# First-pass tiles spread over every step of an eight-part transformer kernel

## The chip, the cores and the metric

The kernel runs on one core of one Trainium2 chip. The metric is the device time of one execution in microseconds.

## The reference

The reference is a two-layer hybrid network on x of shape (4, 1024, 128): four attention parts, each followed by a mixture of experts, each with a layer norm ahead and a residual add behind. With 16 heads of 8 dimensions the four attentions are

```python
# 0: causal
scores = where(causal, q @ k.T / sqrt(8), -inf)
# 1: decay; decay_mask is a mix of two powers of the distance |t - s|
scores = (q @ k.T / sqrt(8)) * decay_mask
# 2: sparse; only 68 offsets n - s are allowed, each with a bias by head
scores = q @ k.T / sqrt(8) + pos_bias
# 3: causal, with rotary embeddings
out = softmax(scores) @ v
```

and the experts are eight two-layer networks per token, of which the router picks two; the second kind adds a shared expert. Everything is fp32.

## The kernel before, in words

**Steps.** Attention is cut into 64 steps: for each of the four layers, each batch row b (4) and each group g of four heads. STEPS lists them. Steps 0 to 15 are causal, 16 to 31 decay, 32 to 47 sparse, 48 to 63 causal with rotary embeddings. K0[n] is the number of score tiles ahead of step n, M0[n] that of its first-pass tiles.

**Two passes.** The softmax subtracts a row maximum, which has to be known before the exponentials. The **first pass** of a step computes q.k in tiles of 128 queries by up to 512 keys (`first_scores`, L715, on TensorE), and VectorE takes each tile's row maxima (`maxima`: L1438 and L1444 in causal layers, L1454 with a table in the others) into the buffer mx. `negate` (L1463) reduces mx to one negated maximum per query, TensorE turns it (`turn_maxima`, L723), ScalarE copies it to a row (`copy_row`, L1265), and SyncE stores that row into the operand QA of the step (`store_row`, L1052; for decay steps also into QF, L1060). The **second pass** computes scores with keys on the partitions, 128 keys by 512 queries (`second_scores`, L751, and L747 for far units of the decay layer). The stored row makes the product come out lowered by the maximum, except in near units of the decay layer: there VectorE first multiplies by the decay table tab_e (L1706), and a separate product adds the negated maximum (`lower_scores`, L767). Sparse steps get their bias from L1706 too (three heads of four) or from three table products (L759). ScalarE takes the exponential into Ex (L1411), and `values` (L734) multiplies it with V once per unit of four heads.

**Units.** A step's second pass is a list of units (query chunk I, key tile j), each of four tiles x = 0 to 3, one for each head: 12 units in causal and sparse steps, 16 in decay steps, where near and far ones alternate. p.UM is the unit before which all first-pass tiles of the next step are taken: 9 of 12, or 14 of 16.

**Order.** Each engine's queue is written out by hand, tile by tile, and runs in order. The first-pass tiles of step n + 1 are taken during step n: three (PRE) at its start, the others by `first_pass_ends` over the units 0 to UM - 1 in proportion to the columns (far units weigh three times), and none in the last units. On TensorE, tile k of a step issues in this order: the second-pass product of tile k + 2 (LAG); the first-pass tiles due in this tile; the lowering of tile k; at x = 2 the values of the unit before; then `ahead`, which issues further first-pass tiles if the ring has room; then the other layers' work. At a step's start TensorE waits for the next step's operands, issues three first-pass tiles, waits for this step's V and stored row (n_stored), and issues the products of tiles 0 and 1. On VectorE, tile k is: L1706 for tile k, then the first-pass tiles due, then the other work.

**Banks.** First-pass tiles and the other layers' products take turns in a ring of three PSUM banks (`ring_tile`, `ring_free`); `ring_time` keeps the tile in which each place is emptied, and `fits` in `ahead` asks whether an early tile would block a later one. Second-pass tiles use three more banks, so the product of tile k + 2 waits for the exponential of tile k - 1.

**Other work.** Projections, finishes, routing and experts of other batch rows are generators (`project_slots` and so on), of which `advance[k]` pieces are run in tile k on every engine. Some steps carry none (21 and 22), most carry 20 to 60.

**SyncE.** At tile 0 of step n it loads tab_e if the head group is new (L1043), the operands of step n + 2 (`load`, L994 and L997, twelve DMAs), and for decay steps the far operands. The tables tab_m for the maxima load up to three steps ahead; those of the first sparse steps (SPARSE0) load at tile 0 of step 31 (L1034), after the decay layer's last tile is taken. `store_row(n + 1)` stands at the first tile of unit UM + 1.

## Time and profile before

| | |
|---|---|
| median of 2 runs | 5097.8 us (5091.0 to 5104.59) |
| profiled execution | 5095.56 us |
| its span, first to last instruction | 5093.8 us |
| TensorE busy | 3585.6 us (70%) |
| VectorE busy | 2983.3 us (59%) |
| ScalarE busy | 2166.3 us (43%) |
| GpSimd busy | 1388.3 us (27%) |
| mean granted TensorE clock | 0.902 |

Busy is the time in which an engine executes something; the rest of its span it waits. PE is TensorE, DVE VectorE, ACT ScalarE, POOL GpSimd, SP SyncE. The decay layer runs from about 1224 to 2915 us, the sparse one to about 4054, and the last causal one to 4926; the rest is the last experts.

### The profile page before, as it was taken

The page shows a single profiled execution, that of the slowest core. Times are in us where ns is not written, and L with a number is a line of the kernel's source. Part 1 is how long each engine was busy: PE and PEld are TensorE (multiplying, and loading weights), DVE is VectorE, ACT ScalarE, POOL GpSimd, SP SyncE. Part 2 cuts the span into 40 slices and gives each one's busy share as a digit, 9 for nine tenths or more (in the row PEclk, how much of TensorE's full clock was granted, in tenths as well). Part 3 has the DMA queues.
Part 4 walks back from the last instruction along what each step waited for, and adds up shares of the span by engine and source line. Part 5 has one row for each costly group of instructions (what it writes and reads, how often), then busy time and mean ns, then how long its engine had stood idle before and what let it go on. Part 6 is the DMA issues. An engine that isn't in the chain of part 4 may idle for free. (4 is left out here: it accounts for less than half of the span.)

```text
span 5093.8 us, 63567 instructions
## 1 busy us (share of the span) xinstructions
PE 3585.6 (70%) x19458; PEld 1385.6 (27%) x19709; DVE 2983.3 (59%) x8980; ACT 2166.3 (43%) x4554; POOL 1388.3 (27%) x1061
## 2 busy tenths in 40 slices
PE   0277868685776667777776677767777787788884
PEld 0023323231221111222222132323323233333332
DVE  3166565555666666666665577676676644545531
ACT  0054636363443343443453353544434444355562
POOL 0010525252131000220121140313323245253355
PEclk9898979797898898998898898999989998899997
DMA  5512122224122212222112221222222221222211
GB/s 142 165 44 52 55 72 56 72 73 102 55 70 59 70 55 64 64 72 62 52 54 55 72 64 43 74 88 71 69 76 63 63 71 53 64 60 55 54 41 51
DMA packets 205183, 343.06 MB, mean 67 GB/s; under 512 B 37110, under 2 KB 108422, under 8 KB 204828
## 3 DMA queue, kind: packets, MB, share of 16 engines
q1 hardware_dynamic: 195040, 307.01, 21.7%
q10 hardware_dynamic: 9804, 31.98, 2.2%
q8 instruction: 158, 2.59, 0.2%
q14 instruction: 181, 1.48, 0.1%
HBM read 284.54 MB, written 85.65 MB: 73 GB/s over the span
## 5 line engine op out<-in xcount | busy, mean ns | idle before, releaser
L1411 ACT ACTIVATE Ex<-bank 128x512 f32<-128x512 f32 (+3 forms) x3328 | 1604.1, 526 | 1631.0 <-PE bank L767 646.1
L1454 DVE CUSTOM_DVE_ANT_0 waste<-bank,tab_m 128x512 bf16<-128x512 f32 (+3 forms) x1792 | 1081.7, 629 | 640.8 <-PE bank L715 610.4
L751 PE MATMUL bank<-QA,KA 128*128 128x512 bf16 (+4 forms) x2659 | 905.8, 357 | 456.4 <-ACT Ex L1411 433.8
L715 PE MATMUL bank<-KA,QA 126*128 126x512 bf16 (+3 forms) x3328 | 1058.2, 367 | 224.2 <-DVE mx L1444 54.0
L734 PE MATMUL bank<-Ex,V_sb 128*9 128x512 f32 (+3 forms) x6656 | 828.0, 572 | 50.1 <-ACT Ex L1411 37.7
L1798 POOL TENSOR_SCALAR common<-common 128x512 f32<-128x512 f32 x272 | 404.9, 1488 | 1449.9 <-ACT common L1378 1027.9
L1706 DVE TENSOR_TENSOR bank<-bank,tab_e 128x512 f32<-128x512 f32 (+1 forms) x1088 | 657.9, 623 | 139.1 <-PE bank L751 59.6
L1438 DVE CUSTOM_DVE_ANT_0 waste<-bank,upto 128x128 bf16<-128x128 f32 (+3 forms) x1024 | 456.6, 487 | 348.2 <-PE bank L715 343.3
L751 PEld LDWEIGHTS bank<-QA,KA 128*128 128x128 bf16 (+1 forms) x2816 | 281.1, 101 | 1026.2 <-ACT Ex L1411 864.0
L715 PEld LDWEIGHTS bank<-KA,QA 126*128 126x128 bf16 x3328 | 307.9, 100 | 898.1 <-DVE mx L1454 248.2
L1444 DVE TENSOR_REDUCE mx<-bank 128x1 f32<-128x512 f32 x512 | 332.2, 685 | 140.6 <-PE bank L715 139.0
L1810 POOL TENSOR_TENSOR common<-common 128x512 f32<-128x512 f32 x272 | 344.6, 1267 | 51.2 <-PE bank L885 32.1
L747 PE MATMUL bank<-QF,KF 97*128 97x512 bf16 x512 | 211.9, 415 | 205.9 <-ACT Ex L1411 198.7
L1818 POOL TENSOR_TENSOR common<-common 128x512 f32<-128x512 f32 x272 | 345.2, 1269 | 21.7 <-DMA common<-wt_d 0.6
L867 PE MATMUL bank<-xT,w_up 128*128 128x512 f32 x576 | 322.8, 644 | 14.7 <-DVE mx L1454 7.6
L885 PE MATMUL bank<-w_down,common 128*128 128x128 f32 x2176 | 302.5, 283 | 33.3 <-POOL common L1818 33.3
L885 PEld LDWEIGHTS bank<-w_down,common 128*128 128x128 f32 x2176 | 284.1, 196 | 94.5 <-POOL common L1818 53.5
L767 PE MATMUL bank<-QA,pick 128*128 128x512 bf16 x418 | 179.8, 430 | 153.4 <-DVE bank L1706 152.2
L754 PE MATMUL bank<-ident_b,upto 128*128 128x128 bf16 x1024 | 225.0, 226 | 4.4 <-issue 2.8
L1724 POOL TENSOR_SCALAR variance<-meanvar 128x8 f32<-128x8 f32 x32 | 7.6, 238 | 781.2 <-DVE meanvar L1481 781.2
L1750 POOL TENSOR_TENSOR common<-common,split 128x512 f32<-128x512 f32 x64 | 75.6, 1182 | 497.9 <-ACT split L1306 229.7
L1372 ACT ACTIVATE common<-bank 128x512 f32<-128x512 f32 x144 | 86.0, 597 | 270.9 <-PE bank L867 244.5
(145 smaller groups left out, 2872.9 us busy)
## 6 DMA issues: line engine op xcount, KB each, us to landing
common<-wt_d SPq DMA_DIRECT2D x272, 256.0 KB, 3.3
q_d<-split SPq DMA_DIRECT2D x192, 96.0 KB, 1.9
k_d<-split SPq DMA_DIRECT2D x192, 96.0 KB, 1.9
tab_e<-decay_t SPq DMA_DIRECT2D x32, 512.0 KB, 5.8
tab_m<-decayb_t SPq DMA_DIRECT2D x32, 480.0 KB, 5.0
QA<-q_d SPq DMA_DIRECT2D x128, 96.0 KB
KA<-k_d SPq DMA_DIRECT2D x128, 96.0 KB
KF<-k_d SPq DMA_DIRECT2D x192, 64.0 KB, 3.2
```

The lines of the kernel that those rows point to most:

```text
L715: nc.tensor.matmul(dst[:, 0:width], QA[n % 3][0:MAX_ROW, hd % 2, i * P:(i + 1) * P], KA[n % 3][0:MAX_ROW, hd, m * CH:m * CH + width], star ...
L734: ins = nc.tensor.matmul(bank[O_BANK][32 * hd:32 * hd + VW, q0:CH], V_sb[:, b, g, j, hd * VW:(hd + 1) * VW], Ex[:, (U0[n] + u) % 2, hd, 0: ...
L751: ins = nc.tensor.matmul(dst, KA[n % 3][rows, hd, j * P:(j + 1) * P], QA[n % 3][rows, hd % 2, I * CH + q0:(I + 1) * CH], start=True, stop= ...
L885: ins = nc.tensor.matmul(bank[Y_BANK][:, k * P:(k + 1) * P], h[item % 2][:, k * P:(k + 1) * P], w_down[:, e, :], start=bool(first and shar ...
L1411: nc.scalar.activation(Ex[:, (U0[n] + u) % 2, hd, 0:CH - q0], score_bank(n, u, x)[:, 0:CH - q0], ACT.Exp).then_inc(exped.sem, 1)
L1438: nc.vector.tensor_tensor_reduce(out=waste[:, s % 2, 0:width], in0=src, in1=upto[:, CH - width:CH], scale=1.0, scalar=NEG * 1e8, op0=ALU.a ...
L1444: nc.vector.tensor_reduce(mx[:, hd, i, m:m + 1], src, AX.X, ALU.max).then_inc(m_taken.sem, 1)
L1454: nc.vector.tensor_tensor_reduce(out=waste[:, s % 2, 0:width], in0=src, in1=tab_m[:, c0:c0 + width], scale=1.0, scalar=NEG * 1e8, op0=ALU. ...
L1706: nc.vector.tensor_tensor(s, s, tab_e[:, hd, c0:c0 + CH - q0], ALU.mult if p.full else ALU.add).then_inc(biased.sem, 1)
L1798: nc.gpsimd.tensor_scalar(poly[q % 2], poly[q % 2], 1.0, None, ALU.add).then_inc(ex_raised.sem, 1)
L1810: nc.gpsimd.tensor_tensor(h[item % 2], poly[q % 2], xh[q % 2], ALU.mult).then_inc(ex_gated.sem, 1)
L1818: nc.gpsimd.tensor_tensor(h[item % 2], h[item % 2], Wb[item % 3], ALU.mult).then_inc(ex_weighted.sem, 1)
```

## The change

The first-pass tiles of all steps form one row, FIRST. `spread_first` lays those of step n over the tiles from unit UM of step n - 2 to unit UM - 1 of step n - 1, so that no tile is without; weights are the columns, times three for far units and two for the sparse head that has its bias from TensorE. TAKEN[k] is how many are taken by tile k, TAKEN_IN the tile in which each is taken. Because the maxima of step n + 1 start before those of step n are all used up, mx has two halves. In TensorE's queue the order within tile k becomes: first-pass tiles due, lowering of tile k, product of tile k + 2, values, `ahead`. The product of tile k + 2 may belong to the next step, and the waits for its stored row or far operands come with it. The wait for V stays at the step's first tile, as does that of decay steps for the stored row. SyncE loads the first sparse tables at unit UM of step 30 instead of tile 0 of step 31. `negate` clears part of mx at the end of each of the last two decay steps.

```diff
-                mx = sb("mx", [P, GH, TPB, 2], where=mem)
+                mx = sb("mx", [P, 2, GH, TPB, 2], where=mem)
...
-                PRE = 3
-
-                def first_pass_ends(n):
...
+                FIRST = [(n, s) for n in range(N) for s in range(PLAN[n].NP)]
+
+                def spread_first():
+                    weight = []
+                    for p in PLAN:
+                        weight += [(CH - q0) * (3 if p.far[u] else 2 if p.adds and x == GH - 1 else 1)
+                                   for u, (I, j, q0) in enumerate(p.units) for x in range(GH)]
+                    taken = [M0[1]] * K0[N]
+                    for n in range(1, N):
+                        a = K0[n - 2] + GH * PLAN[n - 2].UM if n > 1 else 0
+                        z = K0[n - 1] + GH * PLAN[n - 1].UM
+                        sizes = [part[3] for part in PLAN[n].parts]
+                        done = 0
+                        for k in range(a, z):
+                            due = sum(weight[a:k + 1]) * sum(sizes) / sum(weight[a:z])
+                            while done < len(sizes) and sum(sizes[:done + 1]) <= due + 1e-6:
+                                done += 1
+                            taken[k] = M0[n] + done
+                        assert done == len(sizes)
+                        for k in range(z, K0[N]):
+                            taken[k] = M0[n + 1]
+                    return taken
+
+                TAKEN = spread_first()
...
-                    def first_scores(n, some):
-                        p = PLAN[n]
-                        for s in some:
-                            hd, i, m, width = p.parts[s]
+                    def first_scores(some):
+                        for tile in some:
+                            n, s = FIRST[tile]
+                            hd, i, m, width = PLAN[n].parts[s]
+                            if s == 0:
+                                pe.wait_ge(*ready[n % 3](16 * NLOAD * (n // 3 + 1)))
...
-                            for m in range(k, PLAN[n].U * GH):
-                                new = [2 * (K0[n] + m)] * (m > k and max(0, taken_by(n, m) - have))
+                            for m in range(k, min(k + 40, K0[N])):
+                                new = [2 * m] * (m > k and max(0, TAKEN[m] - have))
                                 have += len(new)
-                                for time in new + [2 * (K0[n] + m) + 1] * side_tiles(n, m):
+                                for time in new + [2 * m] * (m in ROW_AT) + [2 * m + 1] * side_tiles(m):
...
+                    def second_ahead(k):
+                        if k >= len(UNITS):
+                            return
+                        n, u, x = UNITS[k]
+                        p = PLAN[n]
+                        if u == 0 and x == 0 and not p.full:
+                            pe.wait_ge(*n_stored(16 * 2 * (n + 1)))
+                        if p.far[u]:
...
+                        second_scores(n, u, x)
+
+                    for k in range(LAG):
+                        second_ahead(k)
+                    for k, (n, u, x) in enumerate(UNITS):
...
-                            if k + LAG < len(units):
-                                second_scores(n, *units[k + LAG])
-                            if more:
-                                first_scores(n + 1, range(issued, taken_by(n, k)))
-                                issued = max(issued, taken_by(n, k))
-                            if p.full and not p.far[u]:
-                                lower_scores(n, u, x)
...
+                        first_scores(range(issued, TAKEN[k]))
+                        issued = max(issued, TAKEN[k])
+                        if p.full and not p.far[u]:
+                            lower_scores(n, u, x)
+                        second_ahead(k + LAG)
...
-                                    if epochs[e][0] - 1 == n and e == SPARSE0:
-                                        load_tab_m(e, range(GH))
+                            if u == p.UM and x == 0 and epochs[SPARSE0][0] - 2 == n:
+                                load_tab_m(SPARSE0, range(GH))
...
-                        if n + 1 < N and PLAN[n].full and not PLAN[n + 1].full:
+                        if n + 2 < N and PLAN[n].full and not PLAN[n + 2].full:
                             v.wait_ge(*n_ready(n + 1))
-                            nc.vector.memset(mx[:, :, 0:TPC, 1], NEG * 1e8).then_inc(mx_cleared.sem, 1)
-                            v.wait_ge(*mx_cleared(1))
+                            nc.vector.memset(mx[:, n % 2, :, 0:TPC, 1], NEG * 1e8).then_inc(mx_cleared.sem, 1)
...
```

## Rows read from the trace of the kernel before

**Rows 1.** The page, busy us of each engine, share of the span, instructions.

```profile
PE 3585.6 (70%) x19458; PEld 1385.6 (27%) x19709; DVE 2983.3 (59%) x8980; ACT 2166.3 (43%) x4554; POOL 1388.3 (27%) x1061
```

**Rows 2.** The page's groups: busy, mean ns | idle before, releaser.

```profile
L1454 DVE CUSTOM_DVE_ANT_0 waste<-bank,tab_m 128x512 bf16<-128x512 f32 (+3 forms) x1792 | 1081.7, 629 | 640.8 <-PE bank L715 610.4
...
L1438 DVE CUSTOM_DVE_ANT_0 waste<-bank,upto 128x128 bf16<-128x128 f32 (+3 forms) x1024 | 456.6, 487 | 348.2 <-PE bank L715 343.3
...
L1444 DVE TENSOR_REDUCE mx<-bank 128x1 f32<-128x512 f32 x512 | 332.2, 685 | 140.6 <-PE bank L715 139.0
```

**Rows 3.** The table of waits, whole span: us in total, times, longest us.

```profile
ACT Ex L1411 <- PE bank L767: 646.1, 403, 21.6
DVE waste L1454 <- PE bank L715: 610.4, 496, 11.2
...
DVE waste L1438 <- PE bank L715: 343.3, 208, 17.3
...
PE bank L767 <- DVE bank L1706: 152.2, 94, 19.5
...
DVE mx L1444 <- PE bank L715: 139.0, 135, 3.3
```

**Rows 4.** Window table: length, busy (x) of PE, PEld, DVE, ACT, POOL, clock, DMA, GB/s.

```profile
1779.80:1868.40 88.60, 59.59 (x285) 13.94 (x289) 60.35 (x161) 35.87 (x68) 0.00 (x0) 0.96 0.18 56
1842.10:1852.90 10.80, 7.11 (x36) 1.55 (x34) 8.35 (x25) 4.33 (x8) 0.00 (x0) 1.00 0.00 0
1852.90:1868.40 15.50, 8.13 (x32) 1.76 (x34) 3.98 (x10) 4.49 (x10) 0.00 (x0) 0.79 0.26 94
2169.00:2272.20 103.20, 76.96 (x370) 25.97 (x375) 66.27 (x170) 47.74 (x88) 28.14 (x21) 0.95 0.21 63
```

**Rows 5.** Timeline of a near unit in step 22: start us, duration us, instruction [idle before].

```profile
1882.35 0.69 DVE L1706 TENSOR_TENSOR bank<-bank,tab_e 128x512 f32<-128x512 f32 x1
...
1882.95 0.68 DVE L1454 CUSTOM_DVE_ANT_0 waste<-bank,tab_m 128x512 bf16<-128x512 f32 x1
1883.08 0.60 ACT L1411 ACTIVATE Ex<-bank 128x512 f32<-128x512 f32 x1 [0.70 <-PE bank L767]
...
1883.82 0.38 PE L747 MATMUL bank<-QF,KF 97*128 97x512 bf16 x1 [0.56 <-ACT Ex L1411]
1884.03 0.38 PE L767 MATMUL bank<-QA,pick 128*128 128x512 bf16 x1
...
1884.34 1.04 PE L734 MATMUL bank<-Ex,V_sb 128*9 128x512 f32 x8
1884.45 0.60 ACT L1411 ACTIVATE Ex<-bank 128x512 f32<-128x512 f32 x1 [0.78 <-PE bank L767]
```

**Rows 6.** Window table: causal step 1, sparse step 33, the border of steps 30 and 31.

```profile
313.40:351.70 38.30, 30.82 (x208) 12.55 (x208) 29.20 (x101) 19.18 (x53) 4.21 (x4) 1.00 0.21 54
351.70:359.40 7.70, 5.96 (x40) 1.59 (x41) 0.29 (x3) 6.35 (x14) 0.00 (x0) 1.00 0.23 54
2980.30:3028.20 47.90, 38.98 (x234) 17.33 (x237) 37.96 (x124) 23.92 (x53) 19.07 (x15) 0.96 0.17 52
3028.20:3042.50 14.30, 11.38 (x70) 4.85 (x69) 9.16 (x18) 8.81 (x18) 8.55 (x7) 1.00 0.23 76
2796.70:2819.00 22.30, 2.85 (x17) 0.90 (x10) 2.90 (x9) 0.75 (x3) 0.00 (x0) 0.58 0.48 149
```

**Rows 7.** Timeline of ScalarE at the border of causal steps 1 and 2.

```profile
354.07 0.27 ACT L1265 ACTIVATE nrow<-bank 32x128 bf16<-32x128 f32 x1 [0.27 <-PE bank L723]
...
359.44 1.08 ACT L1411 ACTIVATE Ex<-bank 128x512 f32<-128x512 f32 x2 [0.60 <-PE bank L754]
```

**Rows 8.** The line of the row's store, L1052: from issue to landing.

```profile
DMA to landing us min/median/max: 1.6/1.7/5.5
```

**Rows 9.** Timeline of VectorE at the border of steps 30 and 31.

```profile
2816.11 0.29 DVE L1454 CUSTOM_DVE_ANT_0 waste<-bank,tab_m 128x128 bf16<-128x128 f32 x1 [25.95 <-DMA tab_m<-biasr_t]
```

**Rows 10.** The line of the maxima's table loads, L1034: from issue to landing.

```profile
DMA to landing us min/median/max: 2.7/4.5/8.7
```

More of the change, by code:

```diff
@@ new lines, in _ @@
+                        if x == VALUES_AT:
+                            if u > 0:
+                                values(n, u - 1)
+                            elif n > 0:
+                                values(n - 1, PLAN[n - 1].U - 1)
+                        issued = ahead(k, issued)
+                        if n + 1 < N and x == GH - 1 and u == p.UM:
+                            turn_maxima(n + 1)
+                        now[0] += 1
+                        for i in range(advance[k]):
+                            next(slots)
@@ L1428, in _, with maxima @@
                 def _(v):
-                    def maxima(n, some):
-                        p = PLAN[n]
-                        for s in some:
+                    def maxima(some):
+                        for tile in some:
+                            n, s = FIRST[tile]
+                            p = PLAN[n]
                             hd, i, m, width = p.parts[s]
@@ L1687, in _ @@
                         next(slots)
-                    maxima(0, range(PLAN[0].NP))
+                    maxima(range(M0[1]))
                     negate(0)
```

104 lines of the change are left out of this document (31 added, 73 removed).

## The prediction, made before the change was run

> **What bounds the kernel now.** The busy line of the page comes first: TensorE 70%, VectorE 59%, ScalarE 43% [rows 1]. No engine is full, so the time lies in waits between in-order queues. The costliest groups show whose work the change moves: the VectorE instructions L1454, L1438 and L1444, which take the row maxima of the first-pass products L715 [rows 2].
>
> The table of waits gives the reason [rows 3]. VectorE stands 610.4 + 343.3 + 139.0 = 1093 us waiting for first-pass products: TensorE has them in its queue, but behind something else. ScalarE stands 646.1 us waiting for the lowering product L767, the matmul that subtracts the row maximum in the decay layer.
>
> A stretch of decay steps with no other layer's work shows both [rows 4]. Step 21 takes 88.6 us. A middle pair of key units (one near, one far) takes 10.8 us, VectorE busy 8.35 of it. The last pair takes 15.5 us with VectorE busy 3.98: the old plan stops the first-pass tiles before it. The timeline of one near unit gives the order [rows 5]: an exponential runs 1883.08 to 1883.68, product L747 for two tiles on starts at 1883.82, lowering L767 only then at 1884.03, and the next exponential at 1884.45. That lowering's own input had been ready since about 1883.04 (0.69 us of L1706 from 1882.35). It stands behind a product that needs the exponential before it.
>
> The window table of a quiet causal and of a loaded sparse step shows the uneven row [rows 6]: VectorE is busy 29.20 of 38.30 us in the first nine units and 0.29 of 7.70 in the last three; in the sparse step 37.96 of 47.90, then 9.16 of 14.30.
>
> **The change, part by part.** The profiled execution is 5095.6 us (span 5093.8), 2.2 under the median of 5097.8. I sum against 5095.6.
>
> **Decay layer, 16 steps: even tiles and lowering first.** Fed, VectorE starts the next instruction 0.60 us after the last [rows 5], so a pair of units owes 12 x 0.60 for 4 of L1706 and 8 tiles, and 0.1 for the small read of each result they don't hide: 7.3 us. With lowering ahead of the product two tiles on, the next exponential waits for its own lowering alone. The remaining loop spans three tiles: L1706 0.69, 0.2 to the lowering and 0.38 in it, exponential 0.60, 0.14 to the next product and 0.38 in it [rows 5], or 2.4 us against 3 x 0.9 us of VectorE work. So VectorE becomes the limit. I add 0.9 us a pair for the values product L734, which holds TensorE for 1.04 us twice a pair, partly behind tiles already issued: 8.2 us instead of 10.8. Eight pairs are 65.6; the row of negated maxima must still be copied, stored and landed at the border, and I leave 3 us: 68.6 for 88.6. That is 20 us for each of the 2 quiet steps. A loaded one (103.2 us, TensorE 76.96 and VectorE 66.27 busy) has both queues near three quarters and the other layer's waits in both; I take half, 10 us, for 14 steps. Bounds: nothing, because those waits may stay, and 20. Sum 40 + 140 = **180 us**.
>
> **Causal layers, 32 steps.** First-pass VectorE work is (456.6 + 332.2)/32 = 24.7 us a step [rows 2]. The last three units hold 3 x 512 of the 9 x 512 columns, so a third, 8.2 us, leaves the first nine. Bounds for the gain: 0, if other waits set those units, and 8.2, if the tail hides all. VectorE waits for L1438's and L1444's products 482 us [rows 3], 15 a step, so tiles are not what fills those units, and the tail is 82% full on ScalarE (6.35 of 7.70, [rows 6]) and will grow. That is nearer the low end: I take 2.5. Times 31 steps (the last has no successor): **77 us**.
>
> **Sparse layer, 16 steps.** Its tiles have the causal ones' widths, so 24.7 us a step again and a third, 8.2, moves. VectorE is 79% busy in the first nine units, so here tiles do set the pace: I take 4.4, between 0 and 8.2. Sum **70 us**.
>
> **Products over the border.** A causal step's first exponential starts 0.60 us after the last one ends [rows 7]; with two score tiles already issued that goes. In exchange the wait for the stored row moves two tiles earlier, and everything in TensorE's queue stands behind it. The row is copied at 354.07, its store lands 1.7 us (median) after issue [rows 8], and the border comes 5.4 us after the copy, of which two tiles are about 1: enough cover. If SyncE is late the price is two tiles, about 1 us a border. I take 0.5 gained for 47 borders, bounds -1.0 to +0.6: **24 us**.
>
> **The sparse tables.** They now load one step earlier, ahead of a border's operand and far loads in SyncE's queue. Before, VectorE stood 25.95 us for the first of them [rows 9] and the stretch from the last exponential to the next lasted 22.3 [rows 6]. The landing takes 4.5 us in the median, 2.7 to 8.7 [rows 10], and VectorE needs the table at once, so some 6 stay: **16 us**. Should the move put the row's store behind those loads, 2 to 3 us of issue is the cost.
>
> **At nothing:** the doubled maxima and a few clears (one small memset each); operand waits of the first tile, since load(n) is issued 36 tiles, some 35 us, before its first use, and its twelve DMAs are unchanged. Without that cover the cost is one landing, 1.7 us as in [rows 8].
>
> **A strict order that speaks against it.** The rows show lowering waits on VectorE that now hold nothing urgent: 152.2 us in 94 times [rows 3]. After the change the product two tiles on stands behind them. By the Trainium skill, "PSUM — Partial Sum Buffer", Engine vs sequencer instructions, matmuls start and complete in program order, so nothing can overtake a blocked lowering. The trace agrees: the product L747 always follows its wait. By that rule in full, 152 us of gain would be lost and the sum would be 215 instead of 367; I take none of it off, as ScalarE cannot use the later product before the lowered one.
>
> Sum 180 + 77 + 70 + 24 + 16 = 367; 5095.6 - 367 = 4728.6, say **4730 us**.
>
> **Rivals.**
> - *The order chokes TensorE (slower).* Mandatory tiles and lowerings stand ahead of the products; when their buffer or L1706 is late, ScalarE starves. Price: each of the 3328 tiles' products can be held by a tile whose buffer VectorE still has, up to its 0.60 a piece [rows 5]; at 0.10 a product, one in six, that is 333 us, and TensorE's 152.2 us of waits of L767 on L1706 [rows 3] are paid by ScalarE too: 485, against the 367 gained: 5095.6 + 118 = 5214. It decides once each such wait passes the 0.9 us that two issued tiles cover. For it: such waits last up to 19.5 us. Against: VectorE's tiles thin out, so buffers free sooner. Chance 0.07.
> - *Other layers' chains hold the steps.* Most steps carry finish, route, experts or projections, whose waits stay. Then only quiet steps gain: 2 x 20, some six causal x 5, the table 16, and a quarter of the 140: 121 us, 4975. Chance 0.27, half of it within 2%.
> - *VectorE's waits nearly vanish everywhere.* Decay 16 x 18, causal 31 x 5, sparse 16 x 6, border and table 40: 579 us, 4517. For it: 1093 us of waits. Chance 0.15.
> - *The row opens in name only:* tiles wait for operands not landed, so they bunch as before. Then lowering alone gains 3 x 0.3 us in 8 units of 16 steps, 115 us, and the table: 4965. Chance 0.05.
>
> **The numbers.** The likeliest case, all parts at about my terms, has 0.46, its own range 4600 to 4860. About 2% (102 us) is what a measurement of this kernel tells from no change. Faster by over 2% (below 4996): 0.46 + 0.15 + 0.05 + over half of 0.27 is 0.80; within 0.13; slower 0.07. For 8 in 10 the range runs from 4530, just above the case of vanished waits, to 5010, into the second rival.
>
> **What would show it.** Lowering: ScalarE's wait on L767 falls from 646 to under 350, and near exponentials start about 0.9 us apart rather than 1.37. Even tiles: VectorE's waits on L715 fall from 1093 to under 700, its busy share rises above 62%, and in the last pair of a quiet decay step it is busy over 6 us, the step 66 to 75. Border: no gap before the first exponential of a causal step. Table: VectorE's wait for it under 8 us. Wrong: if quiet decay steps stay above 80 us, if TensorE's waits on L1706 pass 400 us, or if new waits for the stored row appear on the products.

## The result, and the profile after

The changed kernel takes 4926.1 us in the median of two runs (4925.3 and 4926.8) against 5097.8 before. The ratio is 0.966, with a 95% interval of 0.961 to 0.972. The change is faster by 172 us or 3.4%, which is inside the forecast range and on the forecast side, but less than half of the 367 us that the sum gave. It is outside the 4600 to 4860 us that the forecast gave its likeliest case.

The page of the changed kernel comes first, as before: the busy line [rows 1] and the groups that answer to [rows 2]. In the new numbering L719 is the first-pass product, L738 the values product, L751 and L755 are the products two tiles on (far and other units), L771 is the lowering, L1415 the exponential, L1443, L1449 and L1459 are the maxima, and L1709 is VectorE's decay factor.

```profile
span 4925.0 us, 63597 instructions
PE 3495.7 (71%) x19454; PEld 1390.4 (28%) x19709; DVE 2989.9 (61%) x8981; ACT 2165.1 (44%) x4554; POOL 1385.9 (28%) x1061
L1459 DVE CUSTOM_DVE_ANT_0 waste<-bank,tab_m 128x512 bf16<-128x512 f32 (+3 forms) x1792 | 1083.4, 628 | 492.0 <-PE bank L719 488.7
L738 PE MATMUL bank<-Ex,V_sb 128*9 128x512 f32 (+3 forms) x6656 | 803.9, 557 | 59.4 <-ACT Ex L1415 49.0
L1443 DVE CUSTOM_DVE_ANT_0 waste<-bank,upto 128x128 bf16<-128x128 f32 (+3 forms) x1024 | 467.5, 487 | 322.6 <-PE bank L719 316.9
L1449 DVE TENSOR_REDUCE mx<-bank 128x1 f32<-128x512 f32 x512 | 333.4, 683 | 218.3 <-PE bank L719 217.6
```

VectorE's, ScalarE's and GpSimd's busy times are those of before within 1%. TensorE's is 90 us less, at a mean granted clock of 0.911 against 0.902; a clock 1% higher is worth some 35 us of its 3586 busy ones, an estimate, and the rest was not followed. The clock is not what made the kernel faster: the fourth experiment takes the same time at 0.905 to 0.909. No engine does less work, so the gain is idle time, all of it on VectorE, ScalarE and GpSimd, and the table of waits says which (us in total, times, longest):

```profile
ACT Ex L1415 <- PE bank L771: 512.2, 327, 7.3
DVE waste L1459 <- PE bank L719: 488.7, 503, 4.6
DVE waste L1443 <- PE bank L719: 316.9, 285, 15.9
DVE mx L1449 <- PE bank L719: 217.6, 149, 5.9
PE bank L771 <- DVE bank L1709: 194.1, 181, 6.3
DVE waste L1459 <- DMA tab_m<-biasr_t: 1.1, 1, 1.1
ACT Ex L1415 <- remote: 189.5, 73, 12.7
```

Against [rows 3], ScalarE's wait on the lowering fell by 134 us, from 646.1 to 512.2. These two numbers can be compared with each other, but neither is the whole wait. Both traces hold only 418 of the 512 lowerings (x418 in their groups), and a wait for one whose record is missing is put down to "remote", or, on TensorE, to the next product. Before, that line was

```profile
ACT Ex L1411 <- remote: 183.2, 77, 7.9
```

The kernel with less GpSimd work below changes nothing in these layers, its trace has all 512, and it has no such line:

```profile
ACT Ex L1415 <- PE bank L771: 699.8, 397, 12.1
```

So the whole wait is about 512.2 + 189.5 = 702 us, and was about 829. VectorE's waits on first-pass products hardly fell: 488.7 + 316.9 + 217.6 = 1023 us against 1093. In the decay and sparse layers (L1459) they lost 122 us, but the plain reduction L1449 of the causal layers waits 79 us longer. The stall of 25.95 us for the sparse table [rows 9] is 1.1 us.

The window table of the changed kernel takes the stretches of [rows 4] and [rows 6], bounded by exponentials again: quiet decay step 21; a middle pair and the last pair of quiet step 22; loaded step 25; causal step 1, first nine units and last three; sparse step 33 likewise; last exponential of step 30 to the first of 31.

```profile
1739.82:1822.03 82.21, 58.48 (x285) 14.65 (x289) 60.22 (x160) 35.86 (x68) 0.00 (x0) 0.96 0.20 62
1846.30:1855.70 9.40, 7.03 (x37) 1.77 (x37) 7.51 (x22) 4.33 (x8) 0.00 (x0) 1.00 0.01 2
1894.20:1903.80 9.60, 7.27 (x39) 1.86 (x38) 7.59 (x22) 4.42 (x9) 0.00 (x0) 1.00 0.01 2
2102.80:2195.00 92.20, 70.76 (x371) 26.08 (x376) 65.53 (x169) 47.28 (x89) 28.14 (x21) 1.00 0.24 70
323.95:356.63 32.68, 26.74 (x196) 11.47 (x196) 23.24 (x80) 18.83 (x52) 4.22 (x4) 1.00 0.24 61
356.63:366.72 10.09, 9.00 (x52) 2.57 (x54) 8.18 (x31) 6.56 (x15) 0.00 (x0) 1.00 0.18 41
2847.60:2888.10 40.50, 33.84 (x224) 16.12 (x225) 31.30 (x98) 23.92 (x55) 19.16 (x15) 1.00 0.22 64
2888.10:2906.90 18.80, 14.91 (x81) 5.70 (x81) 14.55 (x42) 8.98 (x18) 9.02 (x7) 1.00 0.17 60
2683.20:2685.70 2.50, 2.50 (x15) 0.56 (x14) 2.41 (x8) 0.66 (x3) 0.00 (x0) 1.00 0.10 35
```

The tiles are even now in the decay layer: the last pair holds VectorE for 7.59 us, before 3.98. The last three causal units hold it for 8.18 us (0.29), and the first nine for 23.24 (29.20). But what the first nine units gain, the last three partly take back: the causal step goes from 38.3 + 7.7 = 46.0 us to 32.7 + 10.1 = 42.8, the sparse one from 62.2 to 59.3.

Summed over the layers, from the first exponential of a stage to that of the next, in one profiled execution each (us):

| stage | before | after | forecast gain | gain |
|---|---|---|---|---|
| ahead of the first exponential | 265.7 | 273.4 | | -7.7 |
| causal, steps 0 to 15 | 958.5 | 948.9 | | 9.6 |
| decay, steps 16 to 29 | 1464.7 | 1363.2 | | 101.5 |
| decay, step 30 with its border | 129.9 | 100.1 | | 29.8 |
| decay, step 31 | 96.5 | 98.4 | | -1.9 |
| sparse, steps 32 to 47 | 1138.9 | 1107.5 | 70 | 31.4 |
| causal, steps 48 to 62 | 871.6 | 865.0 | | 6.6 |
| all decay steps | 1691.1 | 1561.7 | 180 + 16 | 129.4 |
| all causal steps | 1830.1 | 1813.9 | 77 | 16.2 |

The stretch ahead of the first exponential, which no edit below aims at, read 257 to 280 us over the kernels below, and a profiled execution can lie 15 us off its kernel's median (the first experiment's does). So a stage's difference under 10 us is not read alone. The 24 us that the forecast gave to the borders belong to the causal and sparse rows and stand in none. Of the 195 us that failed to come, some 67 are missing in the decay rows, 61 in the causal ones, 39 in the sparse one, and the 24 at the borders.

### The profile page after: what moved, and what is told of

The parts are those of the page before. It is cut to its first block and busy times, and to the rows that moved or that the text cites. A ratio compares the mean times of both kernels' runs of the same rounds, so it can differ in the third digit from the quotient of the medians.

```text
span 4925.0 us, 63597 instructions
## 1 busy us (share of the span) xinstructions
PE 3495.7 (71%) x19454; PEld 1390.4 (28%) x19709; DVE 2989.9 (61%) x8981; ACT 2165.1 (44%) x4554; POOL 1385.9 (28%) x1061
## 5 line engine op out<-in xcount | busy, mean ns | idle before, releaser
L1415 ACT ACTIVATE Ex<-bank 128x512 f32<-128x512 f32 (+3 forms) x3328 | 1604.8, 526 | 1427.2 <-PE bank L771 512.2
L1459 DVE CUSTOM_DVE_ANT_0 waste<-bank,tab_m 128x512 bf16<-128x512 f32 (+3 forms) x1792 | 1083.4, 628 | 492.0 <-PE bank L719 488.7
L755 PE MATMUL bank<-QA,KA 128*128 128x512 bf16 (+4 forms) x2663 | 928.6, 355 | 437.1 <-ACT Ex L1415 344.8
L719 PE MATMUL bank<-KA,QA 126*128 126x512 bf16 (+3 forms) x3328 | 1077.5, 363 | 190.1 <-DVE mx L1449 55.6
L738 PE MATMUL bank<-Ex,V_sb 128*9 128x512 f32 (+3 forms) x6656 | 803.9, 557 | 59.4 <-ACT Ex L1415 49.0
L1709 DVE TENSOR_TENSOR bank<-bank,tab_e 128x512 f32<-128x512 f32 (+1 forms) x1088 | 653.5, 622 | 114.0 <-DMA tab_e<-decay_t 45.2
L1443 DVE CUSTOM_DVE_ANT_0 waste<-bank,upto 128x128 bf16<-128x128 f32 (+3 forms) x1024 | 467.5, 487 | 322.6 <-PE bank L719 316.9
L719 PEld LDWEIGHTS bank<-KA,QA 126*128 126x128 bf16 x3328 | 305.4, 100 | 997.2 <-DVE mx L1459 284.9
L755 PEld LDWEIGHTS bank<-QA,KA 128*128 128x128 bf16 (+1 forms) x2816 | 282.3, 101 | 839.4 <-ACT Ex L1415 674.6
L1449 DVE TENSOR_REDUCE mx<-bank 128x1 f32<-128x512 f32 x512 | 333.4, 683 | 218.3 <-PE bank L719 217.6
L771 PE MATMUL bank<-QA,pick 128*128 128x512 bf16 x418 | 176.3, 422 | 194.7 <-DVE bank L1709 194.1
L751 PE MATMUL bank<-QF,KF 97*128 97x512 bf16 x512 | 204.3, 399 | 109.9 <-ACT Ex L1415 101.9
L1376 ACT ACTIVATE common<-bank 128x512 f32<-128x512 f32 x144 | 86.0, 597 | 273.4 <-PE bank L871 246.6
```

Of the source, the lines that this page charges most:

```text
L719: nc.tensor.matmul(dst[:, 0:width], QA[n % 3][0:MAX_ROW, hd % 2, i * P:(i + 1) * P], KA[n % 3][0:MAX_ROW, hd, m * CH:m * CH + width], star ...
L738: ins = nc.tensor.matmul(bank[O_BANK][32 * hd:32 * hd + VW, q0:CH], V_sb[:, b, g, j, hd * VW:(hd + 1) * VW], Ex[:, (U0[n] + u) % 2, hd, 0: ...
L755: ins = nc.tensor.matmul(dst, KA[n % 3][rows, hd, j * P:(j + 1) * P], QA[n % 3][rows, hd % 2, I * CH + q0:(I + 1) * CH], start=True, stop= ...
L1415: nc.scalar.activation(Ex[:, (U0[n] + u) % 2, hd, 0:CH - q0], score_bank(n, u, x)[:, 0:CH - q0], ACT.Exp).then_inc(exped.sem, 1)
L1443: nc.vector.tensor_tensor_reduce(out=waste[:, s % 2, 0:width], in0=src, in1=upto[:, CH - width:CH], scale=1.0, scalar=NEG * 1e8, op0=ALU.a ...
L1459: nc.vector.tensor_tensor_reduce(out=waste[:, s % 2, 0:width], in0=src, in1=tab_m[:, c0:c0 + width], scale=1.0, scalar=NEG * 1e8, op0=ALU. ...
```

## The experiments

The theory to be tested was the forecast's own, that lowering first and even tiles each carry a large part. Rivals: the order alone does it all; the border or the table does; and, for what failed to come, TensorE's own work, not VectorE's, sets the pace. Medians and 95% intervals are of 4 or 10 executions against 7 or 19 of the kernel before on the same chip. A time of one execution has no interval.

### The product two tiles on goes first again

```diff
+                        second_ahead(k + LAG)
                         first_scores(range(issued, TAKEN[k]))
                         ...
                             lower_scores(n, u, x)
-                        second_ahead(k + LAG)
```

> The changed kernel with one thing undone: in each tile the product two tiles on stands first again, ahead of the first-pass tiles and the lowering. Theory 1 (the order carries the decay layer's gain; spreading the tiles only moves time from the first units to the last): the decay layer loses 80 to 100 of its 129 us and the kernel takes 5000 to 5030 us. Theory 2 (the even row carries the gain): 4925 to 4950 us, with quiet decay steps still at 82 us. The choking theory (mandatory tiles ahead of products starve ScalarE in the causal and sparse layers and ate their gain): those layers become faster than in the changed kernel by 30 us or more.

5084.0 against 5096.2 us, ratio 0.997 (0.996 to 0.999). All of the change except its order inside a tile is worth 12 us. It lies outside the ranges of both theories: the order carries more than the first gave it. The choking theory is refuted, for the causal and sparse layers are 38 us slower than in the changed kernel, not faster (2959.7 against 2921.4). Quiet decay steps take 90.1 and 89.0 us, as before (88.6, 87.8), and ScalarE's wait on the lowering is 612 us (of 418 recorded ones, as before). Even tiles under the old order give nothing in decay steps 16 to 29 (1461.0 against 1464.7).

### Lowering first, alone, in the kernel before

```diff
+                            if p.full and not p.far[u]:
+                                lower_scores(n, u, x)
                             if k + LAG < len(units) and p.far[units[k + LAG][0]]:
                             ...
                                 issued = max(issued, taken_by(n, k))
-                            if p.full and not p.far[u]:
-                                lower_scores(n, u, x)
```

> The kernel before with one thing done: the lowering of a near decay tile is issued ahead of the product two tiles on, which stays ahead of the first-pass tiles. Theory 1: 80 to 100 us less than before, 5000 to 5020 us, all of it in the decay layer. Theory 2: under 30 us less, 5070 us or more. Both: causal and sparse layers as before, within 5 us.

4996.1 against 5096.2 us, ratio 0.981 (0.979 to 0.983): 100 us, as decay steps 16 to 29 show (1464.7 to 1382.5). Quiet steps take 81.6 and 79.0 us. Its waits, with L751, L767, L1411 and L1454 for the changed kernel's L755, L771, L1415 and L1459:

```profile
ACT Ex L1411 <- PE bank L767: 548.7, 312, 21.2
DVE waste L1454 <- PE bank L715: 511.7, 484, 10.0
PE bank L767 <- DVE bank L1706: 211.6, 176, 19.3
```

ScalarE waits 97 us less, and VectorE 99 us less in this group, though no tile was moved (its two causal groups wait as before, 343.2 and 138.6). I read it so that a TensorE that stands less behind a product delivers tiles sooner too.

### The sparse tables one step earlier, alone

```diff
-                                    if epochs[e][0] - 1 == n and e == SPARSE0:
-                                        load_tab_m(e, range(GH))
+                            if u == p.UM and x == 0 and epochs[SPARSE0][0] - 2 == n:
+                                load_tab_m(SPARSE0, range(GH))
```

> The kernel before with one thing done: the first sparse tables load at unit 14 of step 30 instead of the start of step 31. If the move alone carries the 30 us by which step 30 became shorter: about 22 us less, 5075 us, and VectorE waits under 8 us for the first table. If the stall only moves to another wait of the same border (operands, the stored row): 5090 to 5100 us.

5087.9 against 5096.2 us, ratio 0.998 (0.997 to 0.999): 8 us, between the two expectations. The stall is gone from VectorE's waits and step 30 is 21 us shorter (129.9 to 108.7), but step 31 is 6 us longer (96.5 to 102.7): I read this as work that piled up during the stall and ran off quickly behind it; no run tested that by itself.

### No products over the step border

```diff
-                    for k in range(LAG):
-                        second_ahead(k)
 ...
                                 pe.wait_ge(*n_stored(16 * 2 * (n + 1)))
+                            for i in range(LAG):
+                                second_ahead(k + i)
 ...
-                        second_ahead(k + LAG)
+                        if k + LAG < K0[n + 1]:
+                            second_ahead(k + LAG)
```

> The changed kernel with one thing undone: the products of a step's first two tiles are issued at its start, after the waits for V and the stored row, not in the last two tiles of the step before. My forecast had 0.5 us a border, 24 us in causal and sparse steps: 4950 us. If the banks or the row's store hold those products anyway: 4920 to 4935 us. If crossing costs (the earlier wait for the row): below 4920 us.

4922.1 against 5096.2 us, ratio 0.966 (0.964 to 0.968), which is the changed kernel's time within the interval. The crossing gives nothing. At the border of causal steps 1 and 2, where the rows showed a gap of 0.60 us [rows 7], the changed kernel has

```profile
366.72 1.65 ACT L1415 ACTIVATE Ex<-bank 128x512 f32<-128x512 f32 x3 [1.08 <-PE bank L738]
```

and this one 1.64 us. The time from the last exponential of a step to the first of the next, summed over the 30 borders between causal steps, is 25 us before, 30 in the changed kernel and 45 here. So the crossing shortens these gaps by 15 us, which do not reach the kernel's time. At 18 of the 30 the first exponential waits for the values product in the changed kernel; before, at 26 of them, it waited for its own tile's product.

### The whole new order, alone, in the kernel before

```diff
                                 pe.wait_ge(*n_stored(16 * 2 * (n + 1)))
+                            if more:
+                                first_scores(n + 1, range(issued, taken_by(n, k)))
+                                issued = max(issued, taken_by(n, k))
+                            if p.full and not p.far[u]:
+                                lower_scores(n, u, x)
                             if k + LAG < len(units) and p.far[units[k + LAG][0]]:
```

(and the same lines taken out behind the products)

> The kernel before with the changed order in full and nothing else: first-pass tiles due, lowering, then the product two tiles on; the old row of tiles, the old borders and table loads. If the order is all that pays: about 4945 us (before less 100 for the lowering and 50 to 60 for tiles ahead of products). If tiles ahead of products pay only with the even row: 4990 us or more.

4940.0 against 5100.1 us, ratio 0.969 (0.966 to 0.972): 160 us from two moved blocks, with the uneven tiles, the late table and the closed border all kept. Lowering first alone gave 100 us of it; tiles ahead of the products add the other 56 (4996.1 - 4940.0; the two were measured on different chips). Against the kernel before, the order alone gives 111 us in the decay layer (1691.1 to 1579.9), 30 in the causal ones (1830.1 to 1800.5) and 10 in the sparse one. What is left to the row, the table and the border is 14 us, and the stages say where: 21 gained in the sparse layer (1128.8 to 1107.5) and 21 in step 30 (121.2 to 100.1), against 13 lost in the causal ones (1800.5 to 1813.9) and 11 in step 31 (87.4 to 98.4). The kernel with the borders closed has 1113.6 us in the sparse layer, so its 21 may be 15.

### Tiles behind the products, in the changed kernel

```diff
-                        first_scores(range(issued, TAKEN[k]))
-                        issued = max(issued, TAKEN[k])
                         if p.full and not p.far[u]:
                             lower_scores(n, u, x)
                         second_ahead(k + LAG)
+                        first_scores(range(issued, TAKEN[k]))
+                        issued = max(issued, TAKEN[k])
```

> The changed kernel with lowering first, then the product two tiles on, and first-pass tiles last. If lowering ahead is the whole of it: 4920 to 4940 us. If tiles ahead of products carry part of the gain with the even row: 4965 to 4990 us.

4990.8 against 5100.1 us, ratio 0.979 (0.977 to 0.981): 65 us slower than the changed kernel. The same step from the other side gave 56. So lowering first is worth some 100 us, and tiles first some 60 with the old row and with the new.

### One engine's work cut at a time

Four kernels leave out part of one engine's work and keep every wait. Each time is of one execution; the kernel before took 5093.9 us on the same chip.

```diff
-  src = bank[ring_bank["max", n, s]][:, 0:width]
+  src = bank[ring_bank["max", n, s]][:, width - P:width]        (c1, maxima)
-  bank[O_BANK][32 * hd:32 * hd + VW, q0:CH]
+  bank[O_BANK][32 * hd:32 * hd + VW, CH - P:CH]                  (c2, values product)
-  nc.scalar.activation(Ex[:, (U0[n] + u) % 2, hd, 0:CH - q0], ...
+  nc.scalar.activation(Ex[:, (U0[n] + u) % 2, hd, 0:P], ...      (c3, exponentials)
-  nc.gpsimd.tensor_tensor(h[item % 2], h[item % 2], ...
+  nc.gpsimd.tensor_tensor(h[item % 2][:, 0:P], ...               (c4, GpSimd)
```

> The changed kernel, VectorE taking each first-pass maximum over the last 128 columns of its tile only; the products are unchanged. This leaves out most of the maxima. It takes away 0.4 us of VectorE work a full tile, about 14 us a causal or sparse step and 26 us a decay step. If VectorE's tiles set the pace (my forecast for decay and sparse steps): quiet decay steps fall from 82 to under 65 us and sparse steps by 8 us or more. If TensorE's queue sets it: causal steps fall by under 2 us, decay steps by under 8.

> The changed kernel, the values product over the last 128 columns only, so most of the attention output is left out. It takes about 0.6 us off TensorE's queue in each full unit, 5 us a causal or sparse step and 10 us a decay step. If TensorE's queue sets the pace: causal steps fall by 4 us or more each, decay steps by 8 or more. If it is VectorE or the other layers' chains: under 2 us a step.

> The changed kernel, exponentials over the first 128 columns only, so most probabilities are left out. It takes 0.3 us off ScalarE in each full tile, 11 us a causal or sparse step and 20 us a decay step. If ScalarE's turn-round (TensorE waits for the exponential three tiles back) sets the pace: causal steps fall by 5 us or more. If TensorE's own work does: under 3 us.

> The changed kernel, two of GpSimd's three expert instructions on 128 of 512 columns, so part of the experts is left out. If the other layers' chain through GpSimd holds the loaded steps (my rival): loaded causal steps fall by 5 us or more and the sum over the layers by over 100 us. If not: under 30 us in all, and nearly all of that in the last experts behind step 63.

A fifth, later, adds the first-pass products to the first of these:

```diff
-  nc.tensor.matmul(dst[:, 0:width], ...
+  nc.tensor.matmul(dst[:, width - P:width], ...
```

> As the run with VectorE's maxima over the last 128 columns, and the first-pass products over those columns too, so most of the first pass is left out. That takes 0.16 us a full tile off TensorE's queue, 5.6 us a causal or sparse step and 10 us a decay step, 330 us in all. If TensorE's queue returns most of what is taken from it (the values run returned 257 us of about 330): 4680 less 150 to 250, 4430 to 4530 us. If only the values product's place counts: above 4600.

| cut | busy us removed | time | us returned | share |
|---|---|---|---|---|
| values product, TensorE | 803.9 - 364.5 = 439 | 4669.2 | 257 | 59% |
| first products, TensorE (against the maxima's cut) | 1056.5 - 633.7 = 423 | 4547.4 | 133 | 31% |
| maxima, VectorE | 2989.9 - 2028.1 = 962 | 4680.4 | 246 | 26% |
| exponentials, ScalarE | 2165.1 - 1393.4 = 772 | 4791.7 | 134 | 17% |
| two instructions of an expert, GpSimd | 1385.9 - 906.1 = 480 | 4891.9 | 34 | 7%, 31 of it behind the start of step 63 |

Returned is counted against 4926.1 us, for the second row against 4680.4. In the two TensorE rows what is removed is that of the line alone. The other matmuls took longer, at a mean granted clock of 0.885 instead of 0.913 in the first and 0.902 instead of 0.918 in the second. Between complete traces TensorE's whole busy time fell by 3533.7 - 3202.8 = 331 us (against GpSimd's cut) and by 3453.0 - 3166.2 = 287, so the shares are 78% and 46% of that.

Not all of it came as expected. A causal step fell by 2.7 us with short maxima, 3.1 with short values products and 1.5 with short exponentials, a decay step by 6.2, 7.5 and 3.6. So no cut brought, over the layers, what was expected of the engine that sets the pace. With short exponentials the fall stayed under the 3 us named as the sign that TensorE's own work does. The fifth kernel lies between its two ranges. GpSimd's cut is clear: all layers kept their times (1562.4, 1106.0 and 1813.5 us for decay, sparse and causal against 1561.7, 1107.5 and 1813.9).

The stretch of quiet step 21 in the window tables of the first two says it without other layers' work. The maxima cut:

```profile
1644.10:1719.50 75.40, 57.89 (x290) 14.59 (x289) 36.20 (x161) 35.42 (x68) 0.00 (x0) 0.99 0.23 68
```

and the values product cut:

```profile
1653.10:1723.97 70.87, 47.36 (x290) 14.50 (x289) 59.52 (x160) 35.85 (x68) 0.00 (x0) 0.97 0.23 71
```

The step takes 82.2 us in the changed kernel, and 80.8 and 80.6 in the two others that change nothing in it (GpSimd's cut and the closed borders), so 2 us are noise here. Taking 24.0 us off VectorE gives 6.8 back, taking 18.9 off ScalarE 5.1, and taking 11.1 us off TensorE's values product 11.3 (10.3 and 9.9 if counted against GpSimd's cut). VectorE, 60.22 us busy of 82.21, is not the limit that the forecast made of it. The values product, which neither lowering nor tiles can pass, is the one cut whose time comes back in full. It does not hold the step by itself: the other two cuts give something back too.

### Where the values product stands

The group of eight small matmuls stood at the third tile of a unit. Two kernels move it one and two tiles ahead, and nothing is left out:

```diff
-                    LAG, VALUES_AT = 2, 2
+                    LAG, VALUES_AT = 2, 1
```

> The changed kernel with the values product at tile 1 of a unit instead of tile 2. In near decay units it then no longer stands right ahead of the last tile's lowering. If its hold on TensorE's queue there is what keeps a near unit at 5.5 us: quiet decay steps fall by 4 us or more and the kernel to about 4870. If only its length counts, not its place: within 10 us of 4926.

> The changed kernel with the values product at tile 0 of a unit. It waits for the exponential just ahead, as the product two tiles on does anyway. As for tile 1 if place counts, about 4870 us; slower than tile 1, 4900 or more, if the wait for the last exponential of the unit before now holds the first lowerings.

Second tile: 4882.8 against 5100.1 us, ratio 0.957 (0.955 to 0.959). First tile: 4898.6, 0.961 (0.958 to 0.963). So the place counts, though the second tile gained 43 us and not the 56 expected; quiet steps take 78.8 and 77.2 us. The second tile is better in decay steps (16 to 29: 1333.7 against 1380.7 us) and, by 9 us, in causal ones, the first in sparse ones (1072.7 against 1104.0). So both were joined:

```diff
-                        if x == VALUES_AT:
+                        if x == (0 if p.adds else VALUES_AT):
```

> The changed kernel with the values product at tile 0 of a unit in sparse steps and at tile 1 in all others. If place counts as the two single trials say, layer by layer (sparse 1108 to 1073 us, decay 1363 to 1334, causal 18 less): 4845 to 4860 us. If the gain of one layer was paid by the next: about 4880.

4848.8 against 5095.4 us, ratio 0.952 (0.950 to 0.955). It is the best version, 77 us below the change. Quiet step 21 takes 79.0 us. Its trace has all 512 lowerings:

```profile
ACT Ex L1415 <- PE bank L771: 662.0, 352, 11.2
```

Set beside the 646.1 us of before, this would be a longer wait in a kernel that is 247 us faster. It is not: with the waits under "remote" it was 829 us before and 702 in the changed kernel. Before two waits of one name are compared, the counts of the instruction in both traces must be.

### One buffer less for first products, one more for scores

On top of that kernel, three score tiles are issued ahead instead of two, and the bank for the fourth is taken from the ring that first products go through.

```diff
-                RING, S_BANKS, O_BANK, Y_BANK = (0, 1, 2), (3, 4, 5), 6, 7
+                RING, S_BANKS, O_BANK, Y_BANK = (0, 1), (2, 3, 4, 5), 6, 7
...
-                    LAG, VALUES_AT = 2, 1
+                    LAG, VALUES_AT = 3, 1
```

> The kernel of the run before, with four banks for second-pass tiles and two for the ring, and products issued three tiles on instead of two. If the turn-round from exponential to product three tiles on is what couples the queues: 30 us or more faster than that run, 4820 or less. If the ring's depth between TensorE and VectorE matters more: slower than that run by 30 us or more, and VectorE's waits on first-pass products grow by over 150 us.

5156.0 against 5095.4 us, ratio 1.012 (1.010 to 1.014), 307 us slower than the kernel that it starts from. Waits of the joined version:

```profile
DVE waste L1459 <- PE bank L719: 428.7, 416, 6.5
DVE waste L1443 <- PE bank L719: 337.2, 282, 15.9
```

and with a ring of two banks:

```profile
DVE waste L1459 <- PE bank L719: 655.0, 693, 6.9
DVE waste L1443 <- PE bank L719: 385.9, 456, 15.7
PEld bank L719 <- DVE mx L1459: 406.6, 521, 4.4
```

VectorE's waits on first products rise by 344 us, 69 of them for L1449 (187.9 to 257.0). The weight load of the next tile waits for VectorE to empty a bank, and VectorE then waits for the tile. The two edits were made together, so how much is the ring's and how much the third tile's stays open.

## Why the prediction was right and wrong

**Right: the sign, the range and two mechanisms.** Idle time between in-order queues was the bound, and TensorE's order inside a tile was a large part of it: two moved blocks give 160 of 172 us. The loaded decay step 25 gained 103.2 - 92.2 = 11.0 us against 10 forecast, but that is luck: the twelve loaded ones of steps 16 to 29 gained 89.1 us, 7.4 each, and step 25 took 97.0 with the old order. The last pair of a quiet step came out as drawn: 9.60 us with VectorE busy 7.59. The forecast had asked for over 6.

**Wrong: "So VectorE becomes the limit", and with it the 8.2 us of a pair.** This is the step that failed for the decay layers. Quiet steps came to 82.2 and 81.8 us, not 68.6: 6 us gained in place of 20. Step 21 in three stretches, its first pair, the six in the middle, and the last with the border:

```profile
1739.82:1751.23 11.41, 8.78 (x38) 1.90 (x37) 7.55 (x21) 4.83 (x10) 0.00 (x0) 0.85 0.43 126
1751.23:1808.55 57.32, 42.23 (x214) 10.82 (x217) 45.56 (x123) 26.57 (x50) 0.00 (x0) 1.00 0.13 36
1808.55:1822.03 13.48, 7.47 (x37) 1.94 (x37) 7.10 (x20) 4.45 (x10) 0.00 (x0) 0.91 0.33 118
```

A middle pair takes 9.6 us with VectorE busy 7.6 of it (before, the middle pairs took 9.96 to 10.82). The busy term (7.3) was nearly right, and the 0.9 us for the values product was not: VectorE stands idle for 2.0 us a pair. With the values product short, a middle pair takes 8.15 us, which is the forecast's 8.2. The six middle pairs are 8.1 us over the forecast, the first, at a lower granted clock, 3.2, and the last with its border 2.3. In a middle pair of step 22 at full clock:

```profile
1848.03 0.60 ACT L1415 ACTIVATE Ex<-bank 128x512 f32<-128x512 f32 x1 [0.34 <-PE bank L771]
...
1848.14 1.05 PE L738 MATMUL bank<-Ex,V_sb 128*9 128x512 f32 x8
...
1849.76 2.56 ACT L1415 ACTIVATE Ex<-bank 128x512 f32<-128x512 f32 x5 [1.14 <-remote]
```

The fourth near exponential starts 1.73 us after the third ("remote" is a lowering without a record). Another pair of the same step takes 11.0 us, at the lower clock:

```profile
1836.59 0.60 PE L771 MATMUL bank<-QA,pick 128*128 128x512 bf16 x1 [0.27 <-DVE bank L1709]
...
1836.98 0.63 PE L751 MATMUL bank<-QF,KF 97*128 97x512 bf16 x1
...
1837.22 0.60 ACT L1415 ACTIVATE Ex<-bank 128x512 f32<-128x512 f32 x1 [0.55 <-PE bank L771]
...
1837.54 1.90 PE L738 MATMUL bank<-Ex,V_sb 128*9 128x512 f32 x8
...
1839.37 0.61 PE L719 MATMUL bank<-KA,QA 126*128 126x512 bf16 x1
...
1839.77 0.52 PE L771 MATMUL bank<-QA,pick 128*128 128x512 bf16 x1
...
1840.13 0.69 DVE L1459 CUSTOM_DVE_ANT_0 waste<-bank,tab_m 128x512 bf16<-128x512 f32 x1 [1.79 <-PE bank L719]
...
1840.33 2.56 ACT L1415 ACTIVATE Ex<-bank 128x512 f32<-128x512 f32 x5 [2.51 <-PE bank L771]
...
1842.30 1.05 PE L738 MATMUL bank<-Ex,V_sb 128*9 128x512 f32 x8
```

The columns are start, duration, instruction and the idle time before it. The third near exponential of the unit starts at 1837.22. The fourth's lowering and the next tile both stand behind L738. So the exponential comes at 1840.33, after 2.51 us of idle ScalarE; at 0.9 us behind the third it would have come at 1838.1. VectorE idles 1.79 us for its tile. Both engines are held by the same group: at full clock for 1.05 us, here for 1.90. The forecast said it lay "partly behind tiles already issued". The cut of it returned 11.3 us of the step, or 1.4 a pair, and moving it by one tile alone took the step from 82.2 to 78.8. The timeline of before had shown it in the right place, 1.04 us at 1884.34 [rows 5]; what was missing is that the fourth near tile waits for it. That distance was 1.7 us in four of the eight near units of step 21 before, too.

**The causal and sparse terms, 77 + 70.** The move of a third of the first-pass work was right as told (5.96 us of VectorE's work left the first nine causal units), its value was not. In causal step 1 the first nine gained 5.6 us, but the tail lost 2.4: 3.2, near the 2.5 taken. That step carries little other work. Loaded ones did not follow: over steps 0 to 15 the tails went from 225.8 to 267.0 us and the whole from 958.5 to 948.9, and the order alone gave 944.1. So the even row itself is worth nothing there that these profiles show. The 2.5 was taken from bounds with the rows of that one step (GpSimd busy 4.21 us, [rows 6]) and multiplied by 31. Which wait takes the gain back in loaded steps stays open. What the causal layers did gain, 16 us, the order gives alone (30). The sparse steps gained 2.0 each and not 4.4, again by handing back the tail (257.3 to 308.9 us). Of the 31 us some 15 to 21 are the row's (the order alone against the change and against the closed borders), so evening out did help where the forecast gave it most a step, at about 1 us of a ceiling of 8.2. But "here tiles do set the pace" fell: in the kernel with short maxima VectorE is busy 194 us less in these 16 steps (788.9 to 594.5), and they are only 52 us shorter (1107.5 to 1055.2).

**Products over the border, 24.** Nothing (the fourth experiment). The step that failed is "with two score tiles already issued that goes": at that border the gap is 1.08 us and no longer 0.60, now behind the values product. The cover held but for once: one product waits 3.2 us for the stored row in the whole kernel, and none did before.

**The tables, 16.** VectorE's stall went (1.1 us left, forecast under 8), and the stretch at the border fell from 22.3 to 2.5 us, better than taken. Alone the move gave 8 us in the end, presumably because the following step had been running on stored-up work (the third experiment).

**The strict order that speaks against it.** The waits of the lowering on VectorE's decay factor rose from 152.2 to 194.1 us, and to 211.6 with lowering alone. With those that stand under other products, where a lowering has no record, all of TensorE's waits on it rose from 212 to 280 us, and to 284. By the Trainium skill, "PSUM — Partial Sum Buffer", Engine vs sequencer instructions, matmuls start and complete in program order, so what stands behind a waiting one waits too. The trace agrees on the order: in the timeline above the near tile's lowering (1839.77) starts only behind the values product (1837.54). The price of 152 us by that rule in full did not show, for the kernel with lowering first alone gained 100 us net. Whether a part of it was paid is not separated from the gain, so taking nothing off is neither confirmed nor refuted.

**The diagnostics.** ScalarE's wait on the lowering is 512, not under 350. VectorE's waits on tiles are 1023, not under 700. VectorE is busy 61%, not over 62%. Quiet steps take 82, not 66 to 75, and past the 80 named as wrong. The gap before a causal step's first exponential stayed. Near exponentials start 0.81 and 0.94 us apart for the first three (forecast 0.9) in seven of the eight near units of step 21, then 1.73 for the one behind the values product; in the unit at the lower clock above it is 0.81, 1.14 and 3.11. In the decay layer the misses point at that product.

**The rivals.** The one nearest is "other layers' chains hold the steps" (4975 us), for the causal and sparse layers; it had the decay layer wrong, where loaded steps gained 7.4 us and quiet ones 6.2. Of those chains only GpSimd's work is tested, and it holds no step: with 480 us of it gone every layer kept its time. The other engines' part in them was not cut. That the row opens in name only is excluded by VectorE's 7.59 us in the last pair; that the order chokes TensorE by the first experiment, in which the old order is slower in every layer; that VectorE's waits nearly vanish by the 1023 us left.

**What stays open.** Which wait takes up what the cut engines free in loaded steps was not followed wait by wait. Why TensorE's busy time fell by 90 us was not either. No cut returned all of its time over the whole kernel, and together those of maxima and first products leave 4547 us.

## What to carry to other kernels

When no engine is full, do not take a busy share of 60 to 80% in a stretch for a limit: cut one engine's work to a quarter in a throwaway kernel and see what share of it comes back, before you price an edit by that engine's busy time. In an in-order queue, put first what another engine waits for now (here the lowering and the tile), last what needs an instruction not yet done; then look where the longest group that nothing may pass stands: moving it was worth 77 us here, evening out the tiles some 20 in one kind of layer and nothing in another. Of a stall or a gap that is cut at a border, look at what the following step gives back: here 8 us were left of 21. And compare a wait between two traces only where both have recorded the same number of the instructions waited for.

## What the runs showed of the hardware

The clock makes one group cost nearly double inside a single step. In the changed kernel the eight small matmuls of the values product took 1.90 us at 1837.54 and 1.05 us at 1842.30. The window table of that stretch and of the one after it:

```profile
1836.60:1840.40 3.80, 3.80 (x13) 0.59 (x13) 2.01 (x6) 0.74 (x3) 0.00 (x0) 0.55 0.02 7
1840.80:1846.30 5.50, 3.75 (x20) 1.05 (x21) 3.82 (x13) 2.10 (x6) 0.00 (x0) 1.00 0.00 0
```

The granted clock is 0.55, so mostly the lower level of 1.2 GHz, in the first and full in the second. It was full from 1829.8 to 1835.3, too, in which TensorE's matmuls stood idle for about 1.5 us waiting for L1709 (the row at 1835.01 says 1.71, but the weights of a lowering without a record were loaded at 1834.78).

And less work on TensorE can go with a lower clock: with the values product cut the mean granted clock was 0.885 in place of 0.911, and with the first-pass products cut 0.902 in place of 0.918. With the ring of two banks it was 0.889. The kernel with short values products was 257 us faster all the same.
